# Decoder layer with an FP8-rounded FFN: gate weights with their scales folded in, gate matmul in f32

### What does this kernel compute?

```python
def _reorder_quantize_x(x, idx):
    scale = jnp.max(jnp.abs(x)) / GLOBAL_DIV
    xr = (x / scale)[:, idx]
    scale_x = jnp.max(jnp.abs(xr), axis=1, keepdims=True) / FP8_MAX
    qx = _fp8(xr / scale_x)
    return (qx, scale_x, scale)

def _qlinear(qx, scale_x, scale, W, idx, out_idx=None):
    Wr = W[:, idx]
    w_scale = jnp.max(jnp.abs(Wr), axis=1, keepdims=True) / FP8_MAX
    qw = _fp8(Wr / w_scale)
    y = qx * scale_x @ (qw * w_scale).T * scale
    if out_idx is not None:
        y = y[:, out_idx]
    return y
...
    g = _qlinear(qx, sx, sc, w_gate, up_reorder_index, out_idx=down_reorder_index)
    u = _qlinear(qx, sx, sc, w_up, up_reorder_index, out_idx=down_reorder_index)
    t = jax.nn.silu(g) * u
    qt, st, sct = _reorder_quantize_x(t, down_reorder_index)
    y = _qlinear(qt, st, sct, w_down, down_reorder_index)
```

### Which lines change?

The rounded gate weights are multiplied by their scales on ScalarE into f32, transposed in f32 and kept in f32. The gate matmul runs in f32, on an f32 copy of the transposed rounded activations that ScalarE writes beside the bf16 copy. The silu reads the gate from PSUM. VectorE's `scale_gate` is gone, and a gate bank is held until its silu is done, no longer until `g1` is written. GpSimd makes 8 of the 14 diagonal matrices of scales, and TensorE spreads only the scales of up and down. The new f32 tensors share the memory of `wgu_sb`, `xa_exp` and `z2_sb`.

```diff
-        g1, sg, t_val = (area[:, i * 2 * FF:(i + 1) * 2 * FF].rearrange("p (b j) -> p b j", b=2)
-                                for i in range(3))
+        sg, t_val = (area[:, i * 2 * FF:(i + 1) * 2 * FF].rearrange("p (b j) -> p b j", b=2)
+                     for i in range(2))
...
-        qguT = sb("qguT", [P, KC, 2, FF], BF16)
+        qupT = sb("qupT", [P, KC, FF], BF16)
+        gate_w = wgu_sb[:, 0]
+        gate_wT = xa_exp[:, :, :].rearrange("p a m -> p (a m)")[:, 0:KC * FF].rearrange("p (c j) -> p c j", c=KC)
...
+        qxT_f32 = z2_sb[:, :, :].rearrange("p n (c t) -> p n c t", c=KC)
...
-            for i in range(2 * FT + KC):
+            for i in range(FT, 2 * FT + KC):
...
             def scales_row(u):
 
-                if u < 2:
+                if u == 0:
                     for t in range(4):
-                        last = pe.matmul(bank[2 + u][:, t * P:(t + 1) * P], ones[:, :], diag[:, u * FT + t, :],
+                        last = pe.matmul(bank[2][:, t * P:(t + 1) * P], ones[:, :], diag[:, FT + t, :],
                                          start=True, stop=True)
-                elif u == 2:
-                    for a in range(2):
-                        at = a * (FF - 512)
-                        pe.matmul(bank[2][:, at:at + P], ones[:, :], diag[:, a * FT + 4, :], start=True, stop=True)
-                        last = pe.matmul(bank[2][:, at + P:at + P + FLAST], ones[0:FLAST, :],
-                                         diag[0:FLAST, a * FT + 5, 0:FLAST], start=True, stop=True)
                 else:
+                    pe.matmul(bank[3][:, 0:P], ones[:, :], diag[:, FT + 4, :], start=True, stop=True)
+                    pe.matmul(bank[3][:, P:P + FLAST], ones[0:FLAST, :],
+                              diag[0:FLAST, FT + 5, 0:FLAST], start=True, stop=True)
                     for t in range(KC):
-                        last = pe.matmul(bank[3][:, t * P:(t + 1) * P], ones[:, :], diag[:, 2 * FT + t, :],
-                                         start=True, stop=True)
+                        last = pe.matmul(bank[3][:, HID + t * P:HID + (t + 1) * P], ones[:, :],
+                                         diag[:, 2 * FT + t, :], start=True, stop=True)
                 last.then_inc(wsb_ps, 1)
 
-            def weights_T(a):
-
-                pe.wait_ge(w_round, a + 2)
+            def gate_weights_T():
+
+                pe.wait_ge(gate_scaled, FT)
                 for c in range(KC):
-                    b = bank[2 * (1 - a) + c][:, :].bitcast(BF16)
+                    for t in range(4):
+                        last = pe.transpose(bank[2 + c][:, t * P:(t + 1) * P],
+                                            gate_w[:, t, c * P:(c + 1) * P], ident[:, :])
+                    last.then_inc(qwT_ps, 1)
+                for c in range(KC):
+                    for t in range(4, FT):
+                        rows = P if t < FT - 1 else FLAST
+                        at = c * (FF - 512) + (t - 4) * P
+                        last = pe.transpose(bank[6][:, at:at + rows], gate_w[0:rows, t, c * P:(c + 1) * P],
+                                            ident[0:rows, 0:rows])
+                last.then_inc(qwT_ps, 1)
+
+            def up_weights_T():
...
-            def gate_or_up(n, a, k):
-
-                for c in range(KC):
-                    last = pe.matmul(bank[FFN_BANKS[k][a]][:, 0:FH], qxT[:, n, c, :],
-                                     qguT[:, c, a, k * FH:(k + 1) * FH],
-                                     start=(c == 0), stop=(c == KC - 1))
-                return last
-
             def gate(n):
                 for k in range(2):
                     if n == 0:
                         pe.wait_ge(x2_ready, 2)
+                        pe.wait_ge(gate_xT_out, 1)
+                        pe.wait_ge(qwT_out, 7)
+                    else:
+                        pe.wait_ge(silu_done, 2 * n - 1 + k)
+                        if n == 1:
+                            pe.wait_ge(gate_xT_out, 2)
+                        if n == SEQ:
+                            pe.wait_ge(gate_xT_out, 3)
+                        if n == SEQ + 1:
+                            pe.wait_ge(gate_xT_out, 4)
+                    for c in range(KC):
+                        last = pe.matmul(bank[FFN_BANKS[k][0]][:, 0:FH], qxT_f32[:, n, c, :],
+                                         gate_wT[:, c, k * FH:(k + 1) * FH],
+                                         start=(c == 0), stop=(c == KC - 1))
+                    last.then_inc(gate_ps, 1)
+
+            def up(n):
+                for k in range(2):
+                    if n == 0:
                         pe.wait_ge(qxT_out, 1)
-                        pe.wait_ge(qwT_out, 6)
-                    else:
-                        pe.wait_ge(g1_ready[k], n)
+                    if n >= 1:
+                        pe.wait_ge(t_ready, 2 * (n - 1) + k + 1)
                         if n == 1:
                             pe.wait_ge(qxT_out, 2)
                         if n == SEQ:
                             pe.wait_ge(qxT_out, 3)
                         if n == SEQ + 1:
                             pe.wait_ge(qxT_out, 4)
-                    gate_or_up(n, 0, k).then_inc(gate_ps, 1)
-
-            def up(n):
-                for k in range(2):
-                    if n >= 1:
-                        pe.wait_ge(t_ready, 2 * (n - 1) + k + 1)
-                    gate_or_up(n, 1, k).then_inc(up_ps, 1)
+                    for c in range(KC):
+                        last = pe.matmul(bank[FFN_BANKS[k][1]][:, 0:FH], qxT[:, n, c, :],
+                                         qupT[:, c, k * FH:(k + 1) * FH],
+                                         start=(c == 0), stop=(c == KC - 1))
+                    last.then_inc(up_ps, 1)
...
-            pe.wait_ge(diag_ready, 2 * FT + KC)
+            pe.wait_ge(diag_ready, FT + KC)
             pe.wait_ge(attT_out, 4)
             scales_row(0)
             scales_row(1)
             project(1, 0)
-            for u in range(2):
-                pe.wait_ge(wsb_out, 1 + u)
-                scales_row(2 + u)
             pe.wait_ge(x2_ready, 2)
             down_weights_T()
             project(1, 1)
-            pe.wait_ge(wsb_out, 4)
-            weights_T(0)
+            pe.wait_ge(wsb_out, 2)
+            gate_weights_T()
             pe.wait_ge(qwT_out, 2)
-            weights_T(1)
+            up_weights_T()
             pe.wait_ge(x2_ready, 2)
-            pe.wait_ge(qwT_out, 4)
+            pe.wait_ge(qwT_out, 5)
             keep_busy(WARM_UP_FFN, 2)
             rounded_T(0, 0, QX_BANKS[0][0])
             rounded_T(0, 1, QX_BANKS[0][1])
...
                     rounded_T(1, 1, QX_BANKS[1][1])
                     gate(n + 2)
                 if n == NT - 1:
-                    pe.wait_ge(g1_ready[0], NT)
...
+            def scale_gate_weights():
+                act.wait_ge(w_round, 2)
+                for t in range(FT):
+                    copy(gate_w[:, t, :], qgu[:, 0, t * HID:(t + 1) * HID], scale=w_scale[:, t:t + 1]
+                         ).then_inc(gate_scaled, 1)
+
+            def gate_weights_out():
                 for c in range(KC):
-                    act.wait_ge(qwT_ps, 2 * a + c + 3)
-                    copy(qguT[:, c, a, :], bank[2 * (1 - a) + c][:, :].bitcast(BF16)[:, 0:FF]).then_inc(qwT_out, 1)
+                    act.wait_ge(qwT_ps, 3 + c)
+                    copy(gate_wT[:, c, 0:512], bank[2 + c][:, :]).then_inc(qwT_out, 1)
+                act.wait_ge(qwT_ps, 5)
+                copy(gate_wT[:, :, 512:FF],
+                     bank[6][:, 0:2 * (FF - 512)].rearrange("p (c j) -> p c j", c=KC)).then_inc(qwT_out, 1)
+
+            def up_weights_out():
+                for c in range(KC):
+                    act.wait_ge(qwT_ps, 6 + c)
+                    copy(qupT[:, c, :], bank[c][:, :].bitcast(BF16)[:, 0:FF]).then_inc(qwT_out, 1)
 
...
             def z_T(h, part, b):
                 act.wait_ge(qxT_ps, 2 * h + part + 1)
                 lo, hi = (h * SEQ, h * SEQ + 1) if part == 0 else (h * SEQ + 1, (h + 1) * SEQ)
-                copy(qxT[:, lo:hi, :, :],
-                     bank[b][:, :].bitcast(BF16)[:, 0:(hi - lo) * HID].rearrange("p (n c t) -> p n c t", n=hi - lo, c=KC)
-                     ).then_inc(qxT_out, 1)
+                full = bank[b][:, :].bitcast(BF16)[:, 0:(hi - lo) * HID].rearrange(
+                    "p (n c t) -> p n c t", n=hi - lo, c=KC)
+                copy(qxT_f32[:, lo:hi, :, :], full).then_inc(gate_xT_out, 1)
+                copy(qxT[:, lo:hi, :, :], full).then_inc(qxT_out, 1)
 
             def silu(n):
                 for k in range(2):
-                    act.wait_ge(g1_ready[k], n + 1)
+                    act.wait_ge(gate_ps, 2 * n + k + 1)
                     if n >= 2:
                         act.wait_ge(t_ready, 2 * (n - 2) + k + 1)
```

(72 more changed lines are left out.)

### What does the profiler show before the change?

The page is one execution under the profiler, slowest core; times in us unless marked ns, Lnnn a source line. Parts: engine busy times, 40 slices in busy tenths (PEclk is TensorE's granted clock), DMA queues, the critical chain, the costliest instruction groups (busy, mean ns, idle before and its releaser), DMA issues.

```text
span 144.1 us, 1854 instructions
## 1 busy us (share of the span) xinstructions
PE 101.8 (71%) x564; PEld 75.9 (53%) x564; DVE 113.6 (79%) x215; ACT 81.5 (57%) x170; POOL 83.6 (58%) x130
## 2 busy tenths in 40 slices
PE   4639937999999693299996899424375753772881
PEld 4637525576898583389894666112043332341670
DVE  0586995299999998007837979999899999999992
ACT  4068119648695760532089975189257739366740
POOL 6087987770799999500846855375903772746020
PEclk9975895999999999879999999955555698675579
DMA  3996221320000000000000000000000001011112
GB/s 85 324 341 180 73 55 36 111 55 0 5 5 0 0 0 0 0 5 0 0 0 0 0 5 0 0 0 0 0 0 2 12 29 36 0 36 36 39 36 73
DMA packets 6089, 5.68 MB, mean 39 GB/s; under 512 B 1504, under 2 KB 5472, under 8 KB 6080
## 3 DMA queue, kind: packets, MB, share of 16 engines
q1 hardware_dynamic: 4800, 4.13, 9.3%
q0 software_dynamic: 544, 1.44, 3.6%
q10 hardware_dynamic: 736, 0.00, 0.3%
HBM read 4.53 MB, written 1.05 MB: 39 GB/s over the span
## 4 chain that ended last, share of the span: by engine, by line
POOL 29%; PE 21%; DVE 18%; ACT 16%; issue 10%; DMA 3%; SPq 0%; DVEq 0%; ACTq 0%; POOLq 0%
POOL wgu_sb L323 8%; POOL wgu_sb L291 5%; PE bank L528 4%; POOL rstd L266 3%; ACT z_sb L702 3%; POOL diag L315 3%; DMA x_sb<-in_x_dram 3%; PE bank L575 3%; PE bank L420 3%; PE bank L374 3%; PE bank L481 3%; POOL xa_exp L310 3%; DVE stats L916 2%; POOL neg_mean L264 2%; DVE area L1081 2%
## 5 line engine op out<-in xcount | busy, mean ns | idle before, releaser
L344 POOL TENSOR_TENSOR area<-area,wsb_gu 128x352 f32<-128x352 f32 x16 | 17.2, 1095 | 16.0 <-ACT area L771 16.0
L702 ACT ACTIVATE z_sb<-x_sb,shift,rstd 128x256 f32<-128x256 f32 x15 | 7.9, 590 | 16.9 <-POOL shift L268 16.9
L481 PE MATMUL bank<-qguT,qxT 128*128 128x352 bf16 x64 | 15.8, 391 | 2.2 <-DVE t_sb L1093 1.4
L528 PE MATMUL bank<-qwdT,qtT 128*128 128x256 bf16 x48 | 9.4, 350 | 7.9 <-ACT qtT L693 7.9
L374 PE MATMUL bank<-ident,z_sb 128*128 128x128 f32 x32 | 6.9, 387 | 10.3 <-ACT z_sb L702 10.3
L696 ACT ACTIVATE t_big<-t_sb,t_inv 128x704 bf16<-128x704 f32 x8 | 7.0, 879 | 10.9 <-DVE t_inv L1110 10.9
L263 POOL TENSOR_SCALAR veps<-mv 128x4 f32<-128x4 f32 x6 | 1.8, 300 | 17.3 <-DVE mv L921 17.1
L517 PE MATMUL bank<-identb,qt 128*128 128x128 bf16 x48 | 5.5, 272 | 8.8 <-DVE qt L1125 8.7
L481 PEld LDWEIGHTS bank<-qguT,qxT 128*128 128x128 bf16 x64 | 7.2, 121 | 8.3 <-DVE t_sb L1093 2.0
L374 PEld LDWEIGHTS bank<-ident,z_sb 128*128 128x128 f32 x32 | 5.6, 203 | 11.0 <-issue 8.4
L383 PE MATMUL bank<-wqkvT,z1T 128*128 128x384 f32 (+1 forms) x32 | 11.0, 503 | 0.0
(11 more groups left out here) (131 smaller groups left out, 304.5 us busy)
## 6 DMA issues: line engine op xcount, KB each, us to landing
out_dram<-x_sb SPq DMA_DIRECT2D x8, 128.0 KB, 1.7
wd_sb<-in_L_ffn_w_down_dram SPq DMA_DIRECT2D x2, 352.0 KB, 5.6
x_sb<-in_x_dram SPq DMA_DIRECT2D x2, 256.0 KB, 3.9
x_sb<-in_x_dram SPq DMA_DIRECT2D x1, 512.0 KB, 6.9
ctx_sb<-in_ctx_dram SPq DMA_DIRECT2D x1, 512.0 KB, 8.2
wqkv_sb<-n_L_attn_weight_qkv_dram SPq DMA_DIRECT2D x1, 384.0 KB, 5.0
wproj_sb<-_L_attn_weight_proj_dram SPq DMA_DIRECT2D x1, 256.0 KB, 4.6
wgu_sb<-in_L_ffn_w_gate_dram,idx_sb POOLq DMA_INDIRECT x6, 3.0
```

The costliest lines, as they stand in the source:

```text
L344: gp.tensor_tensor(sg[:, n % 2, cols], sg[:, n % 2, cols], wsb_gu[:, 1, cols], ALU.mult).then_inc(sg_scaled, 1)
L481: last = pe.matmul(bank[FFN_BANKS[k][a]][:, 0:FH], qxT[:, n, c, :], qguT[:, c, a, k * FH:(k + 1) * FH], start=(c == 0), stop=(c == KC - 1))
L528: last = pe.matmul(bank[b][:, 0:HID], qtT[:, n % 2, t, :], qwdT[:, t, :], start=(t == 0), stop=(t == FT - 1))
L702: act.activation(dst[:, n, :], src[:, n, :], ACT.Identity, bias=shift[:, ln, n:n + 1], scale=rstd[:, ln, n:n + 1]).then_inc(ready[0], 1)
```

### What were the times without the change?

| what | value |
|---|---|
| time, median of 3 runs | 146.45 us (144.63 to 146.8) |
| the profiled execution: its own time | 145.91 us |
| the profiled execution: its span | 144.1 us |
| mean granted TensorE clock | 0.834 of full |
| busy: PE / DVE / ACT / POOL | 101.8 / 113.6 / 81.5 / 83.6 us |
| of the FFN stretch, 80 to 144 us (64 us): PE / DVE / ACT / POOL | 38.38 / 58.85 / 38.07 / 30.56 us |

### Faster or slower?

The edit cost 4.7% of the run time.

| | before | after |
|---|---|---|
| median | 146.62 us | 152.91 us |
| lowest | 144.63 us | 152.48 us |
| profiled execution: time / span | 145.91 / 144.1 us | 152.95 / 151.1 us |
| mean granted TensorE clock | 0.834 | 0.91 |
| busy: PE / DVE / ACT / POOL | 101.8 / 113.6 / 81.5 / 83.6 us | 110.9 / 106.7 / 84.6 / 78.4 us |

The change makes the kernel slower: the ratio of the times is 1.0466, with a 95% interval of 1.0329 to 1.0603; it is taken from the executions outside the chip's slower state, into which one of four fell on either side (147.12 us before, 158.53 after). VectorE has 6.9 us less to do and TensorE 9.1 us more, at a higher clock.

What follows compares the result with a forecast made beforehand. The prediction took VectorE as the FFN loop's limit, busy 4.90 to 5.00 of 5 us. Its sum was 146.4 + 0.5 + 5.2 - 4.7 + 3 = 150.4 us; it predicted 150.2 us, range 145 to 156.

Steps and rivals of the forecast that it cites:

- The main cause: Ahead of the second half's cross product: three f32 gates, each 1.7 us longer, make its end 5.2 us later.
- The middle of the loop: At clock 0.50 a gate takes about 4.9 us; gates of tiles 4 and 5 hold VectorE for about 3 us.
- The first wrong term: On VectorE after the second half's cross product: ten gate scalings remain to be saved, 4.7 us.
- VectorE's period: Later in the loop: VectorE's new time per tile is 5.1 us, with TensorE's round close to it at about 5.2.
- The second wrong term: Ahead of the loop: 2.1 us fewer diagonals cancel 2.6 us of ScalarE scalings; larger copies and second qxT copy add 0.5 us.
- the denser TensorE would later be granted the full clock: Later in the loop: full clock for TensorE, its work and the wait for the copy taking about 5.2 us a tile.

### Why the forecast of slower held, and which of its terms did not

The forecast was 150.2 us with a range of 145 to 156; the kernel took 152.91 us after 146.62. Its direction and its main cause stand. Two terms of its sum, each by some 4 us or more, were wrong, in opposite directions. That the number came within 3 us is luck to that extent.

**The main cause: the f32 gate matmul.** The prediction said that an f32 matmul of 352 columns takes 0.62 us where bf16 takes 0.19, and that three gates of these stand ahead of the second half's cross product, 5.2 us. Measured: a gate of four took 2.53 us at full clock, where four bf16 matmuls took 0.76, and the way from the first gate to the end of VectorE's addition grew from 8.54 to 14.44 us, by 5.90. Three gates are 5.3 of it; TensorE also waited 1.18 us for a silu to release a bank, and how the other 0.6 us come about wasn't traced further. With nothing changed but the gate's operands back in bf16, the kernel took 144.47 us, 0.983 of before where the change has 1.047. With the f32 gate alone put into the kernel before, it took 152.63 us, 1.044 of before. The f32 gates therefore cost about 9 us in the kernel after, more than the whole loss. By the Trainium skill (FP8 and Floating Point Precision, TensorE Precision Notes) true FP32 makes four passes through the array. The passes themselves don't show in the trace; in time it has a factor of 3.3 (2.53 against 0.76 us), somewhat below four.

**The middle of the loop.** The prediction put 3 us on gates that run at half clock in front of up, transposes and down, and named tiles 4 and 5. The mechanism was right, the place and size only in part. At tile 4 VectorE did wait 2.61 us for up, behind the gate of tile 5, though that gate ran at full clock (2.53 us), and with bf16 gates this wait was still 1.70 us. But the first such gate, and the dearest, was tile 3's. Since the silu now releases the gate bank, this gate waited for a silu that ScalarE's program has behind three normalisations; TensorE idled 5.89 us, the clock fell, and the gate took 5.03 us. VectorE then waited 3.51 us for the up behind it. The step from tile 1 to tile 2 grew from 7.13 to 9.83 us. With that one silu moved ahead of the normalisations the gate ran at 93.4 us in 2.63 us, the step took 6.21, and the kernel took 148.88 us. With bf16 gates TensorE idled the same 5.89 us, and the kernel still took 144.47 us: the late gate costs much only where it is also long. The prediction had read that the wait changed from VectorE's scaling to the silu, and hadn't asked where that silu stands.

**The first wrong term: the saving on VectorE.** The prediction took 4.7 us off for ten scalings, because VectorE was busy 4.9 to 5.0 of 5 us. With bf16 gates, which leaves the saving and the later release of the bank, the stretch from the addition to the last tile took 41.49 us against 41.79 before: 0.3 us. Part of the work became waits for the second half's activations (2.42 us where before had 0.54) and for up (1.70 us). In the last tiles the busy time itself was partly waiting, and VectorE's period, which the prediction put at 5.1 us, was 5.80 to 5.96. The step from tile 5 to tile 6 takes 6.04 us before and 5.96 after, though 0.94 us of work left; one addition of VectorE's rounding, 128x352 (L1140, before L1116), took 0.52 us before and now takes 1.29, next to GpSimd's multiplication by the scales of up. In the step to the last tile, where VectorE has the same work in both kernels, this made 5.94 us of 5.17. Where GpSimd's multiplications were cut to 8 columns, the same VectorE program had steps of 4.72, 5.09 and 4.68 us in place of 5.80, 5.96 and 5.94. Where the removed work was put back into these three tiles as a spare multiplication, they grew by 1.04 us in all (0.86, 0.09 and 0.09) and not by 2.8. That kernel's time rose by 3 us, but the other 2 us lie outside the three steps. The Trainium skill (SBUF — State Buffer, Who interferes with whom and Summary: rules for kernel authors) states that a VectorE instruction with two SBUF inputs contends with a GpSimd instruction that reads SBUF, that the loser fully blocks, and that issue order decides. The trace agrees for L1140 (two SBUF inputs, 0.52 or 1.29 us), and the maximum `t_max`, with one input, takes 0.89 us beside GpSimd or not; the order of issue is seen only as far as the recorded starts show it.

**The second wrong term: the part ahead of the loop.** The prediction let 2.1 us fewer diagonals cancel against 2.6 us of scalings on ScalarE and added 0.5 us. Measured: the first gate came 3.65 us earlier. The six scalings cost less than their 2.50 us: they ran from 55.87 us on, and the cross product waited 1.16 us for the copy behind them, as TensorE's transposes ended only at 57.74. And GpSimd's 12 multiplications behind the diagonals, started 2.1 us earlier, ended before VectorE's long instructions (from 49.5 us on) began and took 5.66 us in place of 11.0, so that GpSimd was done with them at 49.14 and not 56.51 us. Not all of these 7.4 us reached the cross product: GpSimd's two instructions for the last normalised tile then took 1.73 and 2.64 us beside VectorE's long ones, where before each took 0.48, and the cross product of the first half started only 3.07 us earlier. It also ran 0.63 us shorter, at a higher clock. With all 14 diagonals put back they took 10.99 us again, one of them 3.02 us, the cross product started at 63.18 us, later than in either kernel, and the kernel took 159.26 us. In its profiled execution part of the loss was a lower clock (that cross product took 6.64 us, where the changed kernel had 3.72); how much of the 6 us in its other executions is clock stays open.

**The sum as measured, in span:** 3.65 us gained ahead of the loop, 5.90 lost up to the addition, 4.68 lost from there to the last tile, 0.07 lost at the end, together 7.0. The prediction had +0.5, +5.2, -1.7 (that is -4.7 and +3) and 0. Its forecast that the denser TensorE would later be granted the full clock came true (1.00 from 115 to 135 us, where before has 0.74), but no time came with it there, as VectorE and GpSimd set the pace.

### What carries over to other kernels?

Making a matmul f32 to save a multiplication elsewhere pays only if TensorE has the time at the places where program order puts these matmuls: add the longer matmuls up ahead of each result that others wait for, not over the whole loop. When a buffer's release moves to another engine, look up where the releasing instruction stands in that engine's program. And an engine that shows 99% busy isn't shown to be the limit: compare the length of one instruction where its neighbour is idle and where it isn't, since waiting for a shared resource is recorded as work.

### What did the runs show of the hardware that was not expected?

- VectorE and GpSimd lengthen each other's instructions, and which one pays turns on small shifts. GpSimd's 128x256 multiplication took 0.47 us alone and up to 3.02 us beside VectorE's long instructions; VectorE's 128x2 scaling took 0.22 or 0.89 us. With GpSimd's multiplications cut to 8 columns both of VectorE's lengthened instructions were back at 0.51 and 0.22 us.
- A lead that the records show as 0.02 us doesn't tell who waits. In the kernel after GpSimd starts at 129.15 and VectorE at 129.17 us, and VectorE takes 1.29 us. In the kernel with the silu of tile 2 moved ahead of the normalisations:

```profile
125.58 1.33 POOL L347 TENSOR_TENSOR area<-area,wsb_up 128x352 f32<-128x352 f32 x1 [2.82 <-ACT area L807]
125.60 0.52 DVE L1141 SCALAR_TENSOR_TENSOR area<-t_big,area 128x352 f32<-128x352 bf16 x1
```

  Here GpSimd takes 1.33 us (0.93 for the same in the kernel after) and VectorE 0.52, and the step to the next tile is 5.38 us, not 5.94.
- The same code ahead of an edit ran at different clocks in different kernels: the first half's cross product took 3.72 us after, and 5.41 us in the kernel with the spare multiplications, whose instructions up to there are the same. Such differences of 1 to 3 us lie in the times of the experiments, and the steps between tiles are the safer measure.
